# Attention and experts on one core: two score banks reused and masks as products in the last ten slots, with a changed order of transfers

## The diff under test

1. The three score banks become one tensor. From pair `FIRST_TWICE` = 54 on, even pairs write their turned scores to score banks 0 and 1, odd ones to `st` (`pair_banks`). `turned_scores` then waits for one exponential less; pair 54 waits for all maxima.
2. For these ten pairs TensorE adds the mask to the scores by eight more products (`late_masks`, built once by GpSimd), the exponential gives zeros, `mask_probs` is left out, and `weigh_values` waits for the exponentials alone. `keep_warm` runs twice in each of slots 65 to 72.
3. `hid_bank` and `y_bank` are laid on other banks, with the waits that this needs.
4. SP: `stack` moves from offset -11 to -8, that is behind `stack_max` of the batch two before, and most loads move by three slots. VectorE: `take_low` moves from -13 to -12. GpSimd: `mask_probs` stands ahead of `first_deviation`.

```diff
@@ constants
+PROJECT_QK, STACK = -14, -8
+FIRST_TWICE = LAST_S1 + 2 - S2 + (LAST_S1 - S2) % 2
@@ banks
-        hid_bank = [score_bank[0][:, :], score_bank[1][:, :]]
-        y_bank = [score_bank[2][:, :], st[:, 0, :], st[:, 1, :], o_bank[:, :]]
+        hid_bank = [score_bank[2], score_bank[0]]
+        y_bank = [score_bank[1], st[:, 0, :], st[:, 1, :], o_bank[:, :]]
+        def pair_banks(n):
+            return score_banks[:, 0:2, :] if n >= FIRST_TWICE and n % 2 == 0 else st
@@ SP, slot loop
-                b = batch_at(slot, PROJECT_QK + 3)
-                if b is not None:
+                b = batch_at(slot, STACK)
+                if b is not None and b > 1:
                     stack(b)
-                if slot == 9:
+                if slot == 10:
...
-                if slot in (14, 30, 46, 54):
-                    load_rows((14, 30, 46, 54).index(slot))
-                if slot == 38:
+                if slot in (17, 33, 49, 57):
+                    load_rows((17, 33, 49, 57).index(slot))
+                if slot == 41:
@@ GpSimd, before and in its slot loop
+            pool.memset(late_masks[:, :, :, :], 0.0).then_inc(late_base, 1)
+            pool.wait_ge(late_base, 1)
+            for half in range(2):
+                for lo in (0, 64):
+                    pool.wait_ge(late_masks_ready, 4 * half + lo // 32)
+                    own, other = late_masks[lo:lo + 64, half, 0, :], late_masks[lo:lo + 64, half, 1, :]
+                    pool.affine_select(out=own, in_=own, compare_op=ALU.is_ge, fill=MASKED, base=-64 * half,
+                                       pattern=[[1, P]], channel_multiplier=-1).then_inc(late_masks_ready, 1)
+                    pool.affine_select(out=other, in_=other, compare_op=ALU.is_gt, fill=MASKED, base=64 * half,
+                                       pattern=[[-1, P]], channel_multiplier=1).then_inc(late_masks_ready, 1)
...
+                n = quad_at(slot + PV - S2 - 2)
+                if n is not None and 2 * (QUADS * n[0] + n[1]) < FIRST_TWICE:
+                    mask_probs(*n)
                 b = batch_at(slot, PROJECT_OUT + 1)
                 if b is not None:
                     first_deviation(b)
-                n = quad_at(slot + PV - S2 - 2)
-                if n is not None:
-                    mask_probs(*n)
@@ VectorE
-                b = batch_at(slot, PROJECT_QK + 1)
+                b = batch_at(slot, PROJECT_QK + 2)
                 if b is not None:
                     take_low(b)
@@ TensorE, turned_scores
-                if b or p:
-                    pe.wait_ge(exp_done, PAIRS * b + p)
+                n = PAIRS * b + p
+                if n == FIRST_TWICE:
+                    pe.wait_ge(maxima, B * JOBS)
+                elif n > FIRST_TWICE:
+                    pe.wait_ge(exp_done, n - 1)
+                elif n:
+                    pe.wait_ge(exp_done, n)
...
+                            if n >= FIRST_TWICE:
+                                rows, cols = slice(64 * r, 64 * r + 64), slice(64 * half, 64 * half + 64)
+                                late = late_masks[rows, half, 0:2 - kt, :].rearrange("p k c -> p (k c)")
+                                last = mm(to[cols, r, kt * T:kt * P + T], ident_bf[rows, 64 * r:64 * r + 64], late, start=False, stop=True, skip_group_check=True)
@@ weigh_values
-                pe.wait_ge(masked, 2 * (QUADS * b + g) + 2)
+                if 2 * (QUADS * b + g) < FIRST_TWICE:
+                    pe.wait_ge(masked, 2 * (QUADS * b + g) + 2)
+                else:
+                    pe.wait_ge(exp_done, 2 * (QUADS * b + g) + 2)
@@ turn_attention: batch 6 too waits for the logits
+                else:
+                    pe.wait_ge(logits_copied, b)
@@ first_layer
+                if n == 1:
+                    pe.wait_ge(exp_done, B * PAIRS - 1)
@@ slot loop
+                if slot > LAST_S1 + 1 and slot < LAST_S2 - 1:
+                    keep_warm(2, hid_bank[0])
                 if slot == LAST_S2 - 1:
                     pe.wait_ge(w_lo_done, 1)
-                    pe.wait_ge(maxima, B * JOBS)
                     first_layer(0, 0)
```

More of the change, by code:

```diff
@@ L44 @@
 COPY_O, TURN_O, TURN_ATTN, PROJECT_OUT, TURN_X1, LOGITS = 22, 23, 25, 26, 30, 31
-PROJECT_QK = -14
+PROJECT_QK, STACK = -14, -8
 LAST_S1, LAST_S2 = 8 * B - 1, 8 * B - 1 + S2
@@ L87, in sem @@
             return ctx.enter_context(nc.semaphore(name))
-        score_bank = [ctx.enter_context(nc.psum_tensor(f"score_bank{i}", [P, 512], F32)) for i in range(3)]
+        score_banks = ctx.enter_context(nc.psum_tensor("score_banks", [P, 3, 512], F32))
+        score_bank = [score_banks[:, i, :] for i in range(3)]
         st = ctx.enter_context(nc.psum_tensor("st", [P, 2, 512], F32))
@@ L102, in attention_moe @@
         edges = sb("edges", [P, 3, 64], BF16)
+        late_masks = sb("late_masks", [P, 2, 2, P], BF16)
         idle_rows = sb("idle_rows", [P, CH], BF16)
@@ L170, in attention_moe @@
         picked, even_stacked, odd_stacked = sem("picked"), sem("even_stacked"), sem("odd_stacked")
+        late_base, late_masks_ready = sem("late_base"), sem("late_masks_ready")
         ones_late, max_room_zeroed = sem("ones_late"), sem("max_room_zeroed")
@@ L443, in _ @@
                 pool.memset(ks[i], 1.0).then_inc(ones_late, 1)
+            pool.memset(late_masks[:, :, :, :], 0.0).then_inc(late_base, 1)
[8 more added lines that the diff above has]
+                                       pattern=[[-1, P]], channel_multiplier=1).then_inc(late_masks_ready, 1)
+            pool.wait_ge(late_masks_ready, 8)
             pool.wait_ge(half_ready, 1)
             for slot in range(LAST_S2 + 2):
+                n = quad_at(slot + PV - S2 - 2)
+                if n is not None and 2 * (QUADS * n[0] + n[1]) < FIRST_TWICE:
+                    mask_probs(*n)
                 b = batch_at(slot, PROJECT_OUT + 1)
@@ L479, in exponentials @@
                 nc.scalar.activation(probs[g][:, :, two, :].rearrange("p k j c -> p j k c"),
-                                     st[:, :, 0:3 * P].rearrange("p j (k c) -> p j k c", k=3), ACT.Exp, scale=SCALE).then_inc(exp_done, 1)
+                                     pair_banks(PAIRS * b + p)[:, :, 0:3 * P].rearrange("p j (k c) -> p j k c", k=3), ACT.Exp, scale=SCALE).then_inc(exp_done, 1)
             def take_top(b):
@@ L965, in _, with keep_warm @@
             mm = nc.tensor.matmul
-            def keep_warm(count):
+            def keep_warm(count, bank=o_bank[:, :]):
                 for _ in range(count):
-                    mm(o_bank[:, :], idle_rows[:, 0:P], idle_rows[:, :], start=True, stop=True)
+                    mm(bank, idle_rows[:, 0:P], idle_rows[:, :], start=True, stop=True)
             def project_qk(b):
@@ L1046, in turned_scores @@
                     pe.wait_ge(max_stacked[b % STACKS], 32 * max_stacks_in(b))
-                if b or p:
-                    pe.wait_ge(exp_done, PAIRS * b + p)
+                n = PAIRS * b + p
[5 more added lines that the diff above has]
+                    pe.wait_ge(exp_done, n)
+                to = pair_banks(n)
+                whole = 0 < b and n < FIRST_TWICE
+                if n == FIRST_TWICE:
+                    pe.wait_ge(late_masks_ready, 8)
                 for kt in range(2):
@@ L1053, in turned_scores @@
                             at = kt * P + 64 * half
-                            last = mm(st[cols, r, kt * T:kt * P + T], k[rows, p, at:at + 64], q[rows, p, kt * P:T], start=b > 0 or kt == 0, stop=b > 0, skip_group_check=True)
+                            last = mm(to[cols, r, kt * T:kt * P + T], k[rows, p, at:at + 64], q[rows, p, kt * P:T],
+                                      start=whole or kt == 0, stop=whole, skip_group_check=True)
                 for kt in range(2):
@@ L1057, in turned_scores @@
                         for r in range(2):
+                            if n >= FIRST_TWICE:
+                                rows, cols = slice(64 * r, 64 * r + 64), slice(64 * half, 64 * half + 64)
+                                late = late_masks[rows, half, 0:2 - kt, :].rearrange("p k c -> p (k c)")
+                                last = mm(to[cols, r, kt * T:kt * P + T], ident_bf[rows, 64 * r:64 * r + 64], late, start=False, stop=True, skip_group_check=True)
                             if b == 0:
                                 rows, cols = slice(64 * r, 64 * r + 64), slice(64 * half, 64 * half + 64)
-                                last = mm(st[cols, r, kt * T:kt * P + T], pick_max[rows, p, :], max_t[0][rows, kt * P:T], start=False, stop=True, skip_group_check=True)
+                                last = mm(to[cols, r, kt * T:kt * P + T], pick_max[rows, p, :], max_t[0][rows, kt * P:T], start=False, stop=True, skip_group_check=True)
                 last.then_inc(st_ready, 1)
@@ L1277, in _ @@
             unit(0, 4)
-            pe.wait_ge(logits_copied, B - 1)
             turn_attention(B - 1)
```

## The computation

```python
qkv = x @ w_qkv.T                                  # 16 heads of 8 features
att = einsum('bhqd,bhkd->bhqk', q, k) * 8 ** -0.5
allowed = (j <= i) & (j >= i - 127)                # key j, query i
att = softmax(where(allowed, att, -inf))
x1  = layernorm(x + (att @ v merged) @ w_out.T)
# eight experts, two chosen for each token by softmax(x1 @ router_w)
y   = sum over the two: p_e * (gelu(x1 @ w_in[e] + b_in[e]) @ w_out[e] + b_out[e])
out = layernorm(x1 + y)
```

## Baseline

| | us |
|---|---|
| median of 3 runs | 207.93 |
| lowest and highest | 205.0, 209.8 |
| the profiled execution | 209.78 |
| its span, from the first to the last instruction | 208.1 |
| its mean granted TensorE clock | 0.946 |

### Profiler output for the unedited kernel

The page is one execution under the profiler, slowest core; times in us unless marked ns, Lnnn a source line. Parts: engine busy times, 40 slices in busy tenths (PEclk is TensorE's granted clock), DMA queues, the critical chain, the costliest instruction groups (busy, mean ns, idle before and its releaser), DMA issues. The chain is left out here.

```text
span 208.1 us, 6162 instructions
## 1 busy us (share of the span) xinstructions
PE 176.3 (85%) x2444; PEld 124.7 (60%) x2444; DVE 158.6 (76%) x468; ACT 115.2 (55%) x216; POOL 84.2 (40%) x157
## 2 busy tenths in 40 slices
PE   7688977597989989897897876897999979999960
PEld 3354554364656556565565543554998969999960
DVE  7986958259598797795968899607589868998883
ACT  5442076367676766774746566435555396474630
POOL 7940036335383643763735648326012302313003
PEclk9999999969999999999979997559999999999998
DMA  4489495826357366588000000000000001001011
GB/s 141 146 242 241 120 245 170 182 84 149 96 165 161 101 166 147 154 163 202 0 6 5 2 8 0 0 3 0 0 5 0 0 0 54 0 27 28 0 52 50
DMA packets 23127, 17.25 MB, mean 83 GB/s; under 512 B 1827, under 2 KB 21179, under 8 KB 23099
## 3 DMA queue, kind: packets, MB, share of 16 engines
q1 hardware_dynamic: 23099, 16.87, 31.8%
HBM read 9.35 MB, written 7.34 MB: 80 GB/s over the span
## 5 line engine op out<-in xcount | busy, mean ns | idle before, releaser
L479 ACT ACTIVATE probs<-st 128x768 f32<-128x768 f32 x64 | 52.0, 812 | 34.5 <-PE st L1054 31.3
L436 POOL TENSOR_SCALAR_AFFINE_SELECT probs<-probs 128x1024 f32<-128x1024 f32 x32 | 35.0, 1094 | 47.4 <-ACT probs L479 47.4
L706 DVE TENSOR_REDUCE max_parts<-score_bank 128x2 f32<-128x384 f32 x64 | 32.6, 550 | 6.5 <-PE score_bank L1034 6.3
L1054 PE MATMUL st<-stack 51*64 51x256 bf16 (+3 forms) x512 | 24.5, 269 | 11.8 <-ACT probs L479 6.9
L587 ACT ACTIVATE hid<-score_bank,b_in_sb 128x512 f32<-128x512 f32 x32 | 22.0, 687 | 21.2 <-PE score_bank L1156 21.2
L1054 PEld LDWEIGHTS st<-stack 51*64 51x64 bf16 (+1 forms) x512 | 9.6, 109 | 26.9 <-ACT probs L479 13.9
L1076 PE MATMUL o_bank<-probs,v 128*32 128x256 f32 x256 | 22.3, 423 | 3.1 <-POOL probs L438 3.1
L709 DVE TENSOR_REDUCE max_parts<-score_bank 128x4 f32<-128x512 f32 x32 | 20.5, 683 | 4.9 <-PE score_bank L1034 4.8
L1023 PE MATMUL score_bank<-edges,ident_bf 64*64 64x256 bf16 (+1 forms) x192 | 20.1, 308 | 4.2 <-DVE max_parts L706 2.5
L438 POOL TENSOR_SCALAR_AFFINE_SELECT probs<-probs 128x512 f32<-128x512 f32 x32 | 20.8, 649 | 0.0
L853 DVE SCALAR_TENSOR_TENSOR x_rows<-st,gate,x_rows 128x128 f32<-128x128 f32 x64 | 18.1, 343 | 2.4 <-PE st L1170 2.0
(11 more groups left out here) (131 smaller groups left out, 337.4 us busy)
## 6 DMA issues: line engine op xcount, KB each, us to landing
stack<-scratch SPq DMA_DIRECT2D x28, 192.0 KB, 3.9
scratch<-parts SPq DMA_DIRECT2D x16, 192.0 KB, 2.5
scratch<-parts SPq DMA_DIRECT2D x24, 128.0 KB, 2.2
x_rows<-x SPq DMA_DIRECT2D x4, 256.0 KB, 5.4
out<-y_sb SPq DMA_DIRECT2D x8, 128.0 KB, 1.8
x_t_sb<-x_t SPq DMA_DIRECT2D x3, 256.0 KB, 3.5
w_in_sb<-w_in SPq DMA_DIRECT2D x1, 512.0 KB, 6.4
w_out_sb<-w_out SPq DMA_DIRECT2D x1, 512.0 KB, 5.0
```

The source lines that it names most:

```text
L436: pool.affine_select(out=own, in_=own, compare_op=ALU.is_ge, fill=0.0, base=0, pattern=[[0, 2], [0, 4], [1, P]], channel_multiplier=-1).th ...
L479: nc.scalar.activation(probs[g][:, :, two, :].rearrange("p k j c -> p j k c"), st[:, :, 0:3 * P].rearrange("p j (k c) -> p j k c", k=3), A ...
L706: nc.vector.tensor_reduce(top[:, 1, r, pair:pair + 2], bank[:, 0:384].rearrange("p (h c) -> p h c", h=2), X_AXIS, ALU.max, negate=True).th ...
L1054: last = mm(st[cols, r, kt * T:kt * P + T], k[rows, p, at:at + 64], q[rows, p, kt * P:T], start=b > 0 or kt == 0, stop=b > 0, skip_group_c ...
```

## Timing with the edit

The kernel now needs 4.0% less time.

The changed kernel takes 198.15 us (median of 4, 198.02 to 198.71), the kernel before 208.63 (median of 4). The ratio is 0.960, with a 95% interval of 0.948 to 0.972. Forecast were 198.0 us and a range of 194 to 204. Executions of the kernel before spread from 204.4 to 210.0 us, with mean granted clocks between 0.983 and 0.944, and since the ratio leaves out executions that a lower clock made slower, it is nearer to 1 than the medians are.

A forecast was written before the change was run, and what follows sets the result against it. TensorE was taken to set the pace, 85% busy, with half-clock stretches after idle time. Terms 4.3 + 3.4 + 1.7 + 0.7 + 0.6 = 10.7 us gave 199.1 from the profiled run, 197.2 from the median; 198.0 was taken, range 194 to 204.

The forecast's parts named there:

- The last ten slots: Pairs 54 to 63, slots 65 to 74: TensorE's own work remains, 17.7 us at full clock; 3.2 us less, bounds -6.3 and +6.
- rival B: Last ten slots: the clock falls all the same, added products are paid at half clock; net 1.2 us, some 207; chance 0.07.
- One sign named for it: Last ten slots: exponentials less than 1.7 us apart would show the forecast right.
- it holds, since the stretch is then full of products: Last ten slots: clock stays at 2.4 GHz, as at 52 to 66 us, 91% busy; idle products cost 4.2 us.
- The mask of the last quad: End of attention: the last quad's product no longer waits for its GpSimd mask, 1.1 us less.
- The masks off GpSimd: Last ten slots: GpSimd's masks of the last five quads go; only the last quad's wait was given a gain.
- SP's order: Maxima's copy issued ahead of large transfers: batch 1 gains 3.4 us (bounds 0 and 4.0), batch 5 1.7 (-0.5 and 2.7).
- Rival A: Batches 1 and 5: waits stay, transfers in flight set the landing, only the end pays; 204.2 or 202.3 us; chance 0.15.
- Rival C: Batches 2 to 5: big copies issued directly behind the maxima's copy hold it up; slower, 214.2 us; chance 0.04.
- GpSimd's order: Masks before the square root: 0.7 us from batch 5's wait, 0.6 from less overlap with normalisation in six batches; bounds -1 and 2.5.
- The later take of the low part: VectorE, one slot later: maxima of slot 4 go first, the sum in slots 4 to 6 stays; nothing, bounds -1 and +1.
- The line of granted clocks: Profile before: read as 9 nearly everywhere, 6 once, and 9, 7, 5, 5, 5 in the slices at 125 to 141 us.

The follow-up runs named there:

- the base: The changed kernel without the 16 idle products in slots 65 to 72: 195.47 us, ratio 0.946 to the kernel before.
- the end alone: The changed kernel with the orders of SP, GpSimd and VectorE as before, keeping two pairs of banks, masks by TensorE and idle products: 205.06 us, ratio 0.996.

## Review

### Why the prediction was right

The total was right to 0.2 us, with errors in the terms that cancel, and with some luck besides: 198.0 was a choice between 199.1 and 197.2. From profiled execution to profiled execution 10.7 us were forecast and 11.1 measured (209.78 to 198.71).

- **The last ten slots**, 3.2 us forecast: 2.7 by the exponentials' starts. 17.7 us were forecast for the stretch, at full clock. It took 18.2 (111.80, pair 54's scores, to 130.01). The mechanism and the place were right, and rival B (0.07) is out. One sign named for it did not come: the exponentials start 0.97 to 2.80 us apart, not under 1.7. What failed is the step "it holds, since the stretch is then full of products": I had counted the idle products at 4.2 us as the price of that fullness. Without them the stretch is 89% busy and the clock stays, and the 16 cost 2.7 us, 0.17 each and not 0.26, for nothing. (0.26 was the duration of four divided by four; they start 0.22 apart.) The forecast never asked whether the clock would hold without them, and no rival of it did.
- **The mask of the last quad**, 1.1: 1.2. The forecast gave it to the masks as products; GpSimd's order alone takes the same wait away.
- **The masks off GpSimd** in the other quads, priced at nothing: this is the step that was mis-sized most. In the base they are worth 3.2 us, and the last quad's wait is not in that. I had looked for who waits for a mask, and found two of the three long waits; the third, at 127.20, stands right before the long half clock. The cost of masks by GpSimd in the base comes by VectorE, which waits for no mask but is slower beside them.
- **SP's order**, 3.4 + 1.7: 3.8 for batch 1 in the two profiles and 2.3 for batch 5, of which part is half clock; 4.3 by undoing it. The landing in 2.96 us was right (3.06, 3.00). Rival A (0.15) is out. Rival C (0.04) is out: TensorE never waits for the copy in batches 2 to 4 of the changed kernel. The Trainium skill (DMA: Bandwidth & Descriptors, Queues, rings and completion order) has each DMA engine consume descriptors in ring order. The trace agrees with it: with big copies behind it the small one is used after 3.06 and 3.00 us, and with them ahead after 4.8. In batch 5 the forecast counted one load too many ahead of the small copy: `stack(7)` was issued at 88.36 and one load at 90.12, and two more loads stood directly behind it.
- **GpSimd's order**, 0.7 + 0.6: the wait of batch 5 went (0.95), but the whole is 2.9 by undoing it. Less than half of it was forecast. I had taken 0.1 us for a batch from the normalisation; each steady batch shows 0.4 to 0.7 together with the later take, and undoing the order costs 0.2 to 0.3 of it. Undoing it also brings a wait on a mask of batch 4, 0.91 us at 95.76; in the kernel before only a weight load waits there, 0.19 us. The median normalisation fell from 667 to 346 ns; how much of the gain that is, stays open.
- **The later take of the low part**, 0: 0.3 (0.7 in the profiles).
- **The start** gave 0.9 us back, which nothing in the forecast had. It is an effect of the execution and not tied to one part: of the twelve experiments' profiles three (GpSimd's order alone, idle products alone, the base with the earlier take) have the first exponential within 0.02 us of before, the others 0.3 to 0.9 us later, in kernels with one part and with all.
- **The line of granted clocks** was misread: the slices from 125 to 140 us show 7, 5, 5, not 9, 7, 5, 5, 5, and there is a second 7 at 104 to 109. The stretches of the earlier trace rows, on which the sums rest, are right.

### What to carry to other kernels

Before adding idle products to hold the clock, remove the waits and look again: they are worth having where TensorE would stand, and are paid nearly in full where it bounds. A queue that issues in order should put the small transfer that someone waits for ahead of the large ones that have slack, and after each gain the next such place should be looked for, since a faster kernel arrives earlier. When an engine's work is taken away, its price is also what it did to its neighbour: compare the shortest and the median duration of the same instruction there.

### What the runs showed of the hardware

- In the fourteen profiles VectorE's normalisation of 128 x 128 floats runs 224 times: 333 to 349 ns in all 96 cases in which no select of GpSimd runs beside it, and 356 to 1126 in the 128 in which one does. The Trainium skill (GPSIMD Engine Reference, Specifications) says that GpSimd shares its SBUF interfaces with VectorE and contends with it while VectorE runs a two-port mode or reads two inputs from SBUF. The traces agree in the durations; no run here shows the mode.
- The clock fell behind idle time of TensorE of 2.16 us (masks by GpSimd: 7 us at 0.51) and of 2.44 (the kernel before), and did not fall behind 2.63 us (SP's order undone) and 2.28 us (the end alone). Executions of one and the same kernel differ in it: the kernel before had mean clocks from 0.944 to 0.983. What decides stays open here.
- The granted clock isn't the whole record. In the first projection of the changed kernel four products take 1.91 us, starting 0.43 us apart, and of the kernel before 1.07, both with a granted clock of 1.00 in the record:

```profile
4.62 1.91 PE L997 MATMUL misc<-x_t_sb,wqkv_sb 128*128 128x256 f32 x4
```

Twice the time is what half the clock gives elsewhere: four turns of `o_t` take 1.11 us at a granted 0.51 (masks by GpSimd) and 0.63 at 1.00 (the base). So does the start of both kernels, where eight idle products from 1.24 us on take 3.59 us in the changed kernel, some 0.42 each, and later four take 1.04, all at a recorded 1.00. That the real clock was half there is my reading of these durations. The four products of the projection go with the late start: 1.03 to 1.23 us long in the three profiles that start as before, 1.17 and 1.26 in two that start 0.3 later, 1.91 in the three that start 0.9 later, the rest between. Why they were slow for longer in some was not tried.
